# K and V of two wide cross attentions: 64-row products regrouped in pairs

### Which function is being tuned?

```python
xn = layer_norm(x, g_x, b_x)
cn = layer_norm(context, g_c, b_c)                                  # (4, 64, 192)
q = (xn @ Wq).reshape(B, N, H, DH).transpose(0, 2, 1, 3)            # H = 16, DH = 64
k = (cn @ Wk).reshape(B, M, H, DH).transpose(0, 2, 1, 3)            # Wk, Wv: 192 x 1024
v = (cn @ Wv).reshape(B, M, H, DH).transpose(0, 2, 1, 3)
attn = jax.nn.softmax(jnp.einsum('bhid,bhjd->bhij', q, k) * DH ** -0.5, axis=-1)
out = jnp.einsum('bhij,bhjd->bhid', attn, v)
return out.transpose(0, 2, 1, 3).reshape(B, N, H * DH) @ Wo
```

### What does the change do?

The 64 features of the context behind the first 128 are loaded twice, side by side in the free dimension, so that the transposed context holds them on rows 0 to 63 and again on rows 64 to 127; the matching 64 rows of Wk and Wv (and of the norm's scale and bias) are also loaded twice. `project` then takes two banks at a time: the 128-row products of two chunks, one into each bank, then their 64-row products, one on rows 0 to 63 and the other on rows 64 to 127. The loads of the first attention grow by 64 KB of context and 256 KB each of Wk and Wv. The context tiles have 256 columns instead of 192.

```diff
+CR = CD - P
+CK_TWICE = ((0, 0, P, 0), (1, P, CR, 0), (1, P, CR, CR))
...
-            sp.dma_start(self.ctx, self.c["ctx_dram"]).then_inc(self.ctx_loaded, 16)
+            for to, first in ((0, 0), (CD, P)):
+                sp.dma_start(self.ctx[:, :, to:to + CD - first], self.c["ctx_dram"][:, :, first:CD]).then_inc(self.ctx_loaded, 16)
...
-                for k, (k0, kn) in enumerate(CK):
-                    sp.dma_start(self.wkv[0:kn, k, n, :], wts[w][k0:k0 + kn, :]).then_inc(loaded, 16)
+                for k, k0, kn, at in CK_TWICE:
+                    sp.dma_start(self.wkv[at:at + kn, k, n, :], wts[w][k0:k0 + kn, :]).then_inc(loaded, 16)
...
                         bank = take("ctx", 0)
-                        for i in range(CT):
-                            for k, (k0, kn) in enumerate(CK):
-                                ins = nc.tensor.transpose(bank[0:kn, (k * CT + i) * P:(k * CT + i + 1) * P], ctx[:, i, k0:k0 + kn], ident[:])
+                        for k in range(2):
+                            for i in range(CT):
+                                ins = nc.tensor.transpose(bank[:, (k * CT + i) * P:(k * CT + i + 1) * P], ctx[:, i, k * P:(k + 1) * P], ident[:])
                         ins.then_inc(bank_full, 1)
 
                     def project(n, kind, j):
-                        bank = take(kind, j)
+                        banks = [take(kind, 2 * j + r) for r in range(2)]
                         for v in range(2):
-                            cc = 2 * j + v
-                            for k, (k0, kn) in enumerate(CK):
-                                ins = nc.tensor.matmul(bank[:, v * CTOK:(v + 1) * CTOK], wkv[0:kn, k, n, cc * P:(cc + 1) * P], ctxT[0:kn, k, :], start=k == 0, stop=k == 1)
-                        ins.then_inc(bank_full, 1)
+                            cols = slice(v * CTOK, (v + 1) * CTOK)
+                            ccs = [4 * j + v, 4 * j + 2 + v]
+                            for r, cc in enumerate(ccs):
+                                nc.tensor.matmul(banks[r][:, cols], wkv[:, 0, n, cc * P:(cc + 1) * P], ctxT[:, 0, :], start=True, stop=False)
+                            for r, cc in enumerate(ccs):
+                                at = slice(r * CR, (r + 1) * CR)
+                                ins = nc.tensor.matmul(banks[r][:, cols], wkv[at, 1, n, cc * P:(cc + 1) * P], ctxT[at, 1, :], start=False, stop=True)
+                                if v == 1:
+                                    ins.then_inc(bank_full, 1)
...
-                    for j in range(NC // 2):
+                    for j in range(NC // 4):
                         project(0, "k", j)
```

More of the change, by code:

```diff
@@ L845, in __init__ @@
         NC = inner // P
-        sizes = dict(raw=KC * inner, wkv=4 * inner, wo=NC * DM, ctx=CT * CD, gx=2 * KC, gc=2 * KC)
+        sizes = dict(raw=KC * inner, wkv=4 * inner, wo=NC * DM, ctx=CT * 2 * P, gx=2 * KC, gc=2 * KC)
         at, part = 0, {}
@@ L852, in __init__ @@
         self.wo = part["wo"].rearrange("p (c n) -> p c n", n=DM)
-        self.ctx = part["ctx"].rearrange("p (t n) -> p t n", n=CD)
+        self.ctx = part["ctx"].rearrange("p (t n) -> p t n", n=2 * P)
         self.col_x, self.col_c = (part[n].rearrange("p (k j) -> p k j", j=2) for n in ("gx", "gc"))
@@ L860, in load @@
         with self.nc.allow_non_contiguous_dma(reason="vectors by feature"):
-            sp.dma_start(self.ctx, self.c["ctx_dram"]).then_inc(self.ctx_loaded, 16)
+            for to, first in ((0, 0), (CD, P)):
+                sp.dma_start(self.ctx[:, :, to:to + CD - first], self.c["ctx_dram"][:, :, first:CD]).then_inc(self.ctx_loaded, 16)
             sp.dma_start(self.raw, wts["Wq"].rearrange("(k p) n -> p k n", p=P)).then_inc(self.q_loaded, 16)
             for j, n in enumerate(("g", "b")):
-                for k, (k0, kn) in enumerate(CK):
-                    sp.dma_start(self.col_c[0:kn, k, j:j + 1], wts[f"{n}_c"][k0:k0 + kn].rearrange("(p o) -> p o", o=1)).then_inc(self.col_loaded, 16)
+                for k, k0, kn, at in CK_TWICE:
+                    sp.dma_start(self.col_c[at:at + kn, k, j:j + 1], wts[f"{n}_c"][k0:k0 + kn].rearrange("(p o) -> p o", o=1)).then_inc(self.col_loaded, 16)
                 sp.dma_start(self.col_x[:, :, j], wts[f"{n}_x"].rearrange("(k p) -> p k", p=P)).then_inc(self.col_loaded, 16)
             for n, (w, loaded) in enumerate((("Wk", self.k_loaded), ("Wv", self.v_loaded))):
-                for k, (k0, kn) in enumerate(CK):
-                    sp.dma_start(self.wkv[0:kn, k, n, :], wts[w][k0:k0 + kn, :]).then_inc(loaded, 16)
+                for k, k0, kn, at in CK_TWICE:
+                    sp.dma_start(self.wkv[at:at + kn, k, n, :], wts[w][k0:k0 + kn, :]).then_inc(loaded, 16)
             sp.dma_start(self.wo, wts["Wo"].rearrange("(c p) n -> p c n", p=P)).then_inc(self.o_loaded, 16)
     def wait_loaded(self, sp):
[L873 to L876, removed]
+        sp.wait_ge(self.ctx_loaded, 32)
+        sp.wait_ge(self.col_loaded, 16 * 8)
+        sp.wait_ge(self.k_loaded, 48)
+        sp.wait_ge(self.v_loaded, 48)
         sp.wait_ge(self.q_loaded, 16)
@@ L894, in wide_cross_attention @@
             if given is None:
-                raw, wo, wkv, ctx = R.sb("raw", [P, KC, inner])[:], R.sb("wo", [P, NC, DM])[:], R.sb("wkv", [P, 2, 2, inner])[:], R.sb("ctx", [P, CT, CD])[:]
+                raw, wo, wkv, ctx = R.sb("raw", [P, KC, inner])[:], R.sb("wo", [P, NC, DM])[:], R.sb("wkv", [P, 2, 2, inner])[:], R.sb("ctx", [P, CT, 2 * P])[:]
                 gx, gc = (R.sb(n, [P, KC, 2])[:] if norm_ctx else None for n in ("gx", "gc"))
@@ L938, in _ @@
                     if given is None:
-                        sp.dma_start(ctx, c["ctx_dram"]).then_inc(ctx_loaded, 16)
+                        for to, first in ((0, 0), (CD, P)):
+                            sp.dma_start(ctx[:, :, to:to + CD - first], c["ctx_dram"][:, :, first:CD]).then_inc(ctx_loaded, 16)
                         for n, (w, loaded) in enumerate((("Wk", k_loaded), ("Wv", v_loaded))):
-                            for k, (k0, kn) in enumerate(CK):
-                                sp.dma_start(wkv[0:kn, k, n, :], wts[w][k0:k0 + kn, :]).then_inc(loaded, 16)
+                            for k, k0, kn, at in CK_TWICE:
+                                sp.dma_start(wkv[at:at + kn, k, n, :], wts[w][k0:k0 + kn, :]).then_inc(loaded, 16)
                     if bo is not None:
@@ L954, in turn_ctx @@
                     def turn_ctx():
-                        pe.wait_ge(ctx_made if norm_ctx else ctx_loaded, 1 if norm_ctx else 16)
+                        pe.wait_ge(ctx_made if norm_ctx else ctx_loaded, 1 if norm_ctx else 32)
                         bank = take("ctx", 0)
-                        for i in range(CT):
-                            for k, (k0, kn) in enumerate(CK):
-                                ins = nc.tensor.transpose(bank[0:kn, (k * CT + i) * P:(k * CT + i + 1) * P], ctx[:, i, k0:k0 + kn], ident[:])
+                        for k in range(2):
+                            for i in range(CT):
+                                ins = nc.tensor.transpose(bank[:, (k * CT + i) * P:(k * CT + i + 1) * P], ctx[:, i, k * P:(k + 1) * P], ident[:])
                         ins.then_inc(bank_full, 1)
                     def project(n, kind, j):
-                        bank = take(kind, j)
+                        banks = [take(kind, 2 * j + r) for r in range(2)]
                         for v in range(2):
-                            cc = 2 * j + v
-                            for k, (k0, kn) in enumerate(CK):
-                                ins = nc.tensor.matmul(bank[:, v * CTOK:(v + 1) * CTOK], wkv[0:kn, k, n, cc * P:(cc + 1) * P], ctxT[0:kn, k, :], start=k == 0, stop=k == 1)
-                        ins.then_inc(bank_full, 1)
+                            cols = slice(v * CTOK, (v + 1) * CTOK)
[7 more added lines that the diff above has]
+                                    ins.then_inc(bank_full, 1)
                     def turn_wq(j):
@@ L1009, in _ @@
                     emptied_wait(pe, "ctx", 0)
-                    pe.wait_ge(k_loaded, 32)
-                    for j in range(NC // 2):
+                    pe.wait_ge(k_loaded, 48)
+                    for j in range(NC // 4):
                         project(0, "k", j)
@@ L1020, in _ @@
                         turn_xn(g)
-                    pe.wait_ge(v_loaded, 32)
-                    for j in range(NC // 2):
+                    pe.wait_ge(v_loaded, 48)
+                    for j in range(NC // 4):
                         project(1, "v", j)
@@ L1038, in empty @@
                         if kind == "ctx":
-                            for k, (k0, kn) in enumerate(CK):
-                                src = bank[0:kn, k * CTOK:(k + 1) * CTOK]
-                                ins = affine(ctxT[0:kn, k, :], src, gc[0:kn, k, :]) if norm_ctx else plain(ctxT[0:kn, k, :], src)
+                            for k in range(2):
```

(14 more changed lines are left out.)

### Where does the old version spend its time?

The page is one execution under the profiler, slowest core; times in us unless marked ns, Lnnn a source line. Parts: engine busy times, 40 slices in busy tenths (PEclk is TensorE's granted clock), DMA queues, the critical chain, the costliest instruction groups (busy, mean ns, idle before and its releaser), DMA issues. The chain is left out here.

```text
span 2627.2 us, 28469 instructions
## 1 busy us (share of the span) xinstructions
PE 2105.2 (80%) x10309; PEld 1316.8 (50%) x10309; DVE 1709.3 (65%) x2551; ACT 1191.6 (45%) x1889; POOL 587.0 (22%) x346
## 2 busy tenths in 40 slices
PE   5789889695599987969785888888798989283795
PEld 3456556584323324857641444444465654172574
DVE  5555355423677755731287999999864775957775
ACT  2334322110266663411056899999923235402340
POOL 2331112120241203012100566565200210000100
PEclk8899999698799998969987999999979989697896
DMA  6553120343655500034400000000021000000001
GB/s 125 90 87 44 62 97 1 106 151 120 106 73 73 65 1 22 1 109 158 138 33 32 1 1 1 1 1 1 34 91 37 0 1 0 0 8 5 17 1 39
DMA packets 107526, 126.70 MB, mean 48 GB/s; under 512 B 14823, under 2 KB 98676, under 8 KB 106357
## 3 DMA queue, kind: packets, MB, share of 16 engines
q1 hardware_dynamic: 99094, 112.27, 18.4%
q0 software_dynamic: 2880, 7.48, 0.8%
q10 hardware_dynamic: 5408, 5.07, 0.6%
HBM read 91.11 MB, written 33.29 MB: 47 GB/s over the span
## 5 line engine op out<-in xcount | busy, mean ns | idle before, releaser
L3351 DVE TENSOR_TENSOR_SCAN l2s_h<-l2w_aw 128x2048 f32<-128x2048 f32 x64 | 290.1, 4533 | 5.6 <-ACT l2s_rs L3474 5.6
L3279 PE MATMUL l2s_big<-g_xn,g_ident 128*128 128x512 f32 x512 | 259.5, 609 | 5.3 <-ACT l2s_dt L3478 4.2
L3438 POOL TENSOR_SCALAR l2w_aw<-l2w_aw 128x2048 f32<-128x2048 f32 x64 | 210.8, 3293 | 141.5 <-DVE l2w_aw L3343 136.3
L591 DVE TENSOR_REDUCE l1at_nm<-l1at_s 128x1 f32<-128x512 f32 x256 | 161.9, 683 | 64.0 <-PE l1at_s L441 63.1
L3271 PE MATMUL l2s_c_ps<-g_ident,l2s_h 128*128 128x128 f32 x1024 | 149.3, 279 | 55.5 <-ACT g_xn L3467 36.7
L3271 PEld LDWEIGHTS l2s_c_ps<-g_ident,l2s_h 128*128 128x128 f32 x1024 | 117.8, 142 | 146.2 <-issue 86.5
L691 ACT ACTIVATE g_xn<-l1at_s 128x512 f32<-128x512 f32 x256 | 143.6, 598 | 82.0 <-PE l1at_s L465 81.3
L3467 ACT ACTIVATE g_xn<-l2s_c_ps,l2s_ct 128x512 f32<-128x512 f32 x256 | 162.6, 685 | 16.2 <-PE l2s_c_ps L3271 15.9
L3460 ACT ACTIVATE l2w_aw<-l2s_dt,l2w_A 128x2048 f32<-128x2048 f32 x64 | 128.1, 2003 | 0.0
L591 DVE TENSOR_REDUCE l0at_nm<-l0at_s 128x2 f32<-128x384 f32 x128 | 69.7, 556 | 88.9 <-PE l0at_s L441 87.5
L3279 PEld LDWEIGHTS l2s_big<-g_xn,g_ident 128*128 128x128 f32 x512 | 82.3, 191 | 81.9 <-ACT g_xn L3467 59.0
(11 more groups left out here) (869 smaller groups left out, 4839.5 us busy)
## 6 DMA issues: line engine op xcount, KB each, us to landing
l1f_w<-in_L_ffn_w_dram SPq DMA_DIRECT2D x16, 1024.0 KB, 6.4
l0f_w<-L_ffn_experts_inter_dram SPq DMA_DIRECT2D x7, 1024.0 KB, 5.3
l0f_w<-n_L_ffn_experts_out_dram SPq DMA_DIRECT2D x7, 1024.0 KB, 9.8
l0at_qs<-l0at_parts SPq DMA_DIRECT2D x18, 256.0 KB, 8.7
l0at_ks<-l0at_parts SPq DMA_DIRECT2D x18, 256.0 KB, 18.0
l1at_qs<-l1at_parts SPq DMA_DIRECT2D x18, 256.0 KB, 8.8
l1at_ks<-l1at_parts SPq DMA_DIRECT2D x18, 256.0 KB, 20.5
expert_rows<-g_zeros SPq DMA_DIRECT2D x1, 4096.0 KB, 12.8
```

What stands on the lines that cost most here:

```text
L591: V.tensor_reduce(nm[:, s % 2, qts[0]:qts[-1] + 1, r], s1[:, u % 3, 0:len(qts) * KEYS].rearrange("p (q k) -> p q k", k=KEYS), AX, ALU.max, ...
L3279: nc.tensor.matmul(acc[:, tb, :], ident[:], hCT[:, tb, :], start=n == 0, stop=n == NST - 1).then_inc(acc_done, 1)
L3351: V.tensor_tensor_scan(out=h_all[:, i % 2].rearrange("p c t -> p (c t)"), data0=dA[:, i % 2].rearrange("p c t -> p (c t)"), data1=wd[:, i ...
L3438: nc.gpsimd.tensor_scalar(wd[:, i % 3], wd[:, i % 3], 10.0, -10.0, ALU.min, ALU.max).then_inc(clipped, 1)
```

### How long did it take before?

| | before |
|---|---|
| median of 3 executions (lowest to highest) | 2630.13 us (2629.99 to 2634.95) |
| the profiled execution: time / span of the core | 2628.91 us / 2627.2 us |
| TensorE (PE) busy, matmuls | 2105.2 us (80%) |
| weight loads (PEld) busy | 1316.8 us (50%) |
| VectorE (DVE) / ScalarE (ACT) busy | 1709.3 us (65%) / 1191.6 us (45%) |
| granted TensorE clock, mean | 0.903 |
| preparing block of the first attention, first product to first scores | 286.0 to 337.1 us of the span |
| the same of the second attention | 1945.1 to 2005.4 us |

### What did the forecast say?

TensorE was taken to set the pace between loaded weights and first scores in both wide cross attentions. Savings of 7.2 + 3 - 0.3, about 10 us, gave 2620 us, range 2615 to 2627.

### Did it help?

The edit saved 0.56% of the run time.

The changed kernel takes 2615.91 us (median of 7 executions, 2611.52 to 2622.67) against 2629.99 us (7 executions, 2627.28 to 2636.84): ratio 0.9944, 95% interval 0.9928 to 0.9959, so 11 to 19 us less.

The account below looks back on a forecast made before the run.

Parts of the forecast that it names:

- 10 in all: Both wide cross attentions: 7.2 us from three full-clock projections, 3 from the second K projection, less 0.3 for loads.
- that bound: Second attention's K projection: full-clock gain, or up to twice that if the low clock ends earlier; 3 us taken.
- the 17.83 us: Second attention's K projection before the change: 31 records at half clock, granted 0.50.
- not 2.4: Each full-clock projection: four pairs, each saving 0.5 to 0.7 us, give 2.0 to 2.8 us; 2.4 taken.
- the price of a record: First attention's projections: 9.60/33 = 0.29 us a record whatever its depth, so a pair of products takes 1.16 us before.
- 0.3 us for 0.5 MB more of weights: First attention's start: added weight loads cost 0.3 us, where the DMA wait on the query weights was 2.6 us.
- The feared way to be slower: Shortened projections: granted clock falls and stays at 0.50, costing some 10 us in each attention, for 2640 us; slower 0.05.

### Why was the prediction right, and where its terms were off?

The forecast was 2620 us, within 2615 to 2627, faster; 2615.91 us was measured, 14 us less than before. The direction and the mechanism held: TensorE sets the pace in both preparing blocks, and shorter projections reached the end of the program. Three of its terms were mis-sized, and that the time still fell inside the range is in part luck. In the profiled execution the two blocks gained 3.7 and 13.9 us where the prediction had 10 in all; 17.6 us would have ended at 2612 us, below the range, but the unchanged stages behind gave 3.9 us back.

**The main cause is the K projection of the second attention, and there the clock.** The prediction gave it 3 us: 2.4 us if the clock rose at the same moment as before, up to twice that if the low clock ended earlier. The step that failed is that bound. It doubled what the regrouping saves and left out that the products which stay also run at the full clock once it has risen. The projection was worth about 11 us of its stage: it took 17.1 us before (the 17.83 us that the prediction names overlap with the folding) and 8.4 after, and the folding behind it fell from 9.3 to 7.0 us. At the full clock the regrouping of a projection saves about 3.3 us, so some 8 us of the 11 are clock. Before, the granted clock was 0.50 (1.2 GHz) through nearly the whole K projection and 3.6 us of the folding, although the profile shows TensorE without a gap in it (17.07 us busy of 17.10). After, it rose to 1.00 (2.4 GHz) 3.6 us after the projection began.

This is the kernel and not one lucky execution. In four traces with the old K form, 128-row and 64-row products in turn, in the second attention (before; only the first attention changed; only the loads changed; only the second V changed) the clock rose 3.4 to 3.7 us into the folding. In three with the new form (all changed; only the second attention; only its K) it rose 3.5 to 5.4 us after K began. With new K alone the block took 49.2 us against 60.3, and the kernel's ratio was 0.9973 (0.9964 to 0.9982); with new V alone 57.1 us and 0.9999 (0.9986 to 1.0013). With the pair on the same rows instead of side by side, the clock stayed low through K again (14.9 us at 0.51), in one trace. So in the second attention side by side is what goes with the early rise.

Two things limit that reading. First, the change does not set where the low clock begins. It fell within 0.3 us of K's start in the four traces with the old form and with new K alone, but 6.6 and 4.9 us ahead of K with all changed and with only the second attention changed; the low stretch lasted 20.5 us in the four, and 3.4, 10.2 and 10.2 us in the others. Second, side-by-side products are not needed for a rise. In the first attention, where 128-row transposes of the query weights stand ahead of K, the clock rose before K began in five of eight traces, and with only the second V changed it rose 1.9 us into a K projection of the old form. The old form also kept a clock that was already up: its V projection ran 9.7 us at 1.00. What the traces show of the old form is that a low clock outlasted 17 us of it, four times out of four. The Trainium skill, "TensorE: Matmul & The Clock Gate", section "What's actually happening", says that the clock follows how busy TensorE has recently been. The rises read here came during work or within 0.6 us of it, which agrees; but records without a gap were not enough, so a full busy row of TensorE does not tell the clock. Why the chip treats the two forms differently was not tested.

**A projection at the full clock saved 3.3 us, not 2.4.** The step that failed was the price of a record, taken as 0.29 us "whatever its depth" and kept for the 128-row records, so that only the 64-row records became cheaper. That price held a change of depth. Unmixed 128-row records of this size take 0.216 us and side-by-side 64-row records 0.109 us. The old order changed depth 16 times in a projection (9.94 us for 32 records; 32 x 0.216 = 6.91, if a 64-row record alone costs the same as a 128-row one; the other 3.03 us are 0.19 us a change); the new order changes 8 times (6.67 us; 16 x 0.216 + 16 x 0.109 = 5.20; 0.18 us a change). With the new order but both products of a pair on the same rows, eight records took 2.12 us, between the 2.49 of the old order and the 1.69 of the new one side by side: 8 x 0.216 = 1.73 and two changes of 0.19. So the new order brought 1.5 us of a projection and the two halves at once 1.7. That the remainder is a cost of changing depth is an estimate worked out from three orders that agree, not measured by itself, and the new order also alternates banks. The Trainium skill, "TensorEngine Tiling (Array Packing)", section "Key Properties", says that a change of tiling mode drains TensorE; a remainder of 0.18 to 0.19 us a change fits that, but no run shows the drain itself.

**The added loads cost 2.6 us at the start of the first attention, not 0.3.** The step that failed set 0.3 us for 0.5 MB more of weights, beside a wait of 2.6 us for the query weights, and did not look at the context, for which the stage waits first; the change put a second piece behind the context and more bytes beside both. TensorE's wait for the context grew from 5.28 to 8.49 us, and the K projection started at 294.2 instead of 291.6 us. With the loads alone the wait was 8.46 us and the kernel took 2633.38 us against 2630.65 (ratio 1.0011, 0.9997 to 1.0025, so the time alone does not show a loss; the wait does). Whether the second context piece or the weights hold the context up was not separated. The Trainium skill, "DMA: Bandwidth & Descriptors", section "Issuing engines are not separate DMA queues", says that loads issued by different engines share the same 16 DMA engines; from 284 to 289 us their mean busy share was 0.99 in the kernel before and 1.00 in the kernel after, so the added bytes had to share them with the context.

**Sum.** In the profiled execution the first attention brought -3.7 us (its two projections and the folding, less the loads), the stages up to the second another -0.5, the second preparing block -13.9, and the unchanged stages behind gave back 3.9: -14.2 us. Of the 3.9 us, 3.2 are one stretch of the next layer's cross attention that ran at a clock of 0.67 instead of 1.00. It took 10.5 us in the four profiled executions with a regrouped K projection in the second attention (in one of them with both products of a pair on the same rows) and 7.3 us in the four with the old one. Why the clock fell there was not tested. By the median, the first attention changed alone took 2625.92 us against 2630.65 and the second alone 2619.26. The feared way to be slower, a clock that falls in the shorter projections and stays low, did not come in the second attention; once, with only the first attention changed, the clock fell 0.7 us into the first K projection, behind a wait of 1.89 us for its weights, and stayed low for 3.4 us.

### What carries over to other kernels?

For a contraction of 128 plus 64 rows, try ordering the products by depth and placing the 64-row remainders of two outputs on the two row halves: here 9.9 us became 6.7, about half of it from the order alone. Read the granted clock beside the busy time before pricing a stretch, and price the products that stay at either level too: the one projection at half clock brought 11 of the 14 us by which its block shortened. Where the copy of operands that such pairing needs is loaded at a stage's start, look at the first load that the stage waits for, not at the bytes.

### What was not expected of the hardware?

TensorE's records in the second K projection of the old form followed each other without a gap for 17 us at a granted clock of 0.50, in four traces alike, and the clock rose only in the folding, 3.4 to 3.7 us after its side-by-side products had begun; in the first attention it rose behind 128-row transposes. A change between 128-row and 64-row float32 products of 256 columns cost an estimated 0.18 to 0.19 us, worked out from three orders. A second context piece of 64 KB and 512 KB more of weights lengthened TensorE's wait for the context by 3.2 us.
